# Attention node stage: logits and shares of all node tiles made at once, table bias as a product with ones, copied out by ScalarE

## The edit

Logits, weights and shares are made once for all 52 tiles, before the pipeline over chunks, from one table `att` that is loaded in four parts and from transposes that are all made first. The bias of the table becomes the first of three matmuls into the same PSUM columns (ones of one row times the bias row), the copy out of PSUM goes from VectorE to ScalarE, between ScalarE's exponential and its deviations, and the weights are loaded after the first chunk's data. TensorE no longer waits for the weights at the start of the stage. Waits on `share_done` by chunk become waits on `sums_done` by chunk.

```diff
...
     W2 = 2 * HEADS
     DEEP = 3
     with Phase(nc, "n2") as ph:
-        w, mean_b = ph.sb("w", [P, KH, D]), ph.sb("mean_b", [P, D])
+        PARTS = 4
+        w, mean_b = ph.sb("w", [P, KH, D]), ph.sb("mean_b", [1, D])
         X, H, neg, O = (pair_of(ph, n, [P, CT, D]) for n in ("X", "H", "neg", "O"))
         hT = pair_of(ph, "hT", [P, KH, CN])
-        att = pair_of(ph, "att", [P, CT, W2])
-        both_l, both_w = (pair_of(ph, n, [P, 2, CT, HEADS]) for n in ("both_l", "both_w"))
-        top, den = (pair_of(ph, n, [P, CT, HEADS]) for n in ("top", "den"))
+        att = ph.sb("att", [P, NT, W2])
+        both_l, both_w = (ph.sb(n, [P, 2, NT, HEADS]) for n in ("both_l", "both_w"))
+        top, den = (ph.sb(n, [P, NT, HEADS]) for n in ("top", "den"))
         agg = ph.sb("agg", [P, CT * HEADS, HID])
         stats, mv = pair_of(ph, "stats", [P, CT, 6]), pair_of(ph, "mv", [P, CT, 2])
         std, rstd, shift = (pair_of(ph, n, [P, CT]) for n in ("std", "rstd", "shift"))
         ps = ph.ps("psU", DEEP * CT * D)
         psU = [ps[:, r * CT * D:(r + 1) * CT * D] for r in range(DEEP)]
         psd = ph.ps("psd", 1024)
-        dd_of = lambda n: psd[:, n % 2 * 512:n % 2 * 512 + CT * W2].rearrange("p (t n) -> p t n", n=W2)
+        dd = psd[:, 0:NT * W2].rearrange("p (t n) -> p t n", n=W2)
         S = ph.sem
-        w_in = S("w_in")
-        att_in, h_in, x_in, x_stored, o_stored = ([S(f"{n}{p}") for p in range(2)]
-                                                  for n in ("att_in", "h_in", "x_in", "x_stored", "o_stored"))
+        w_in, att_in = S("w_in"), S("att_in")
+        h_in, x_in, x_stored, o_stored = ([S(f"{n}{p}") for p in range(2)] for n in ("h_in", "x_in", "x_stored", "o_stored"))
+        sums_done = S("sums_done")
         back_done, link_l, l_done, w_done = S("back_done"), S("link_l"), S("l_done"), S("w_done")
         link_w, share_done, link_h, h_done = S("link_w"), S("share_done"), S("link_h"), S("h_done")
         neg_done, exp_done, link_x, x_done = S("neg_done"), S("exp_done"), S("link_x"), S("x_done")
...
 
             @block.sync
             def _(sp):
-                sp.dma_start(w[:, :, :], by_half(dram["mean_w"])).then_inc(w_in, 16)
-                sp.dma_start(mean_b[:, :], on_all(dram["mean_b"], D)).then_inc(w_in, 16)
+                for q in range(PARTS):
+                    part = NT // PARTS
+                    sp.dma_start(att[:, q * part:(q + 1) * part, :],
+                                 dram["att_tab"][q * part * P:(q + 1) * part * P, :].rearrange("(t p) n -> p t n", p=P)
+                                 ).then_inc(att_in, 16)
+
+                def weights_in():
+                    sp.dma_start(w[:, :, :], by_half(dram["mean_w"])).then_inc(w_in, 16)
+                    sp.dma_start(mean_b[:, :], on_all(dram["mean_b"], D, 1)).then_inc(w_in, 16)
+
                 sp.dma_start(dram["deg_row"][:, :], acc[W2:W2 + 1, KH, 0:NP]).then_inc(deg_out, 16)
 
                 def loads(n):
                     p = n % 2
-                    after(sp, share_done, n - 1)
-                    sp.dma_start(att[p][:, :, :], node_rows(dram["att_tab"], n)).then_inc(att_in[p], 16)
                     after(sp, link_x, n - 1)
                     sp.dma_start(H[p][:, :, :], node_rows(dram["tab1"][:, 0:D], n)).then_inc(h_in[p], 16)
                     after(sp, norm_done, n - 1)
...
                 def step(new, mid, old):
                     if new is not None:
                         loads(new)
+                    if new == 0:
+                        weights_in()
                     if mid is not None:
                         residual_out(mid)
 
...
             def _(act):
                 act.preload_act_table_set(EXP_LN)
 
-                def weights(n):
-                    act.wait_ge(l_done, n + 1)
-                    after(act, h_done, n - 1)
-                    nc.scalar.activation(both_w[n % 2][:, :, :, :], both_l[n % 2][:, :, :, :], ACT.Exp).then_inc(w_done, 1)
+                act.wait_ge(l_done, 1)
+                nc.scalar.activation(both_w[:, :, :, :], both_l[:, :, :, :], ACT.Exp).then_inc(w_done, 1)
 
                 def negative(n):
                     act.wait_ge(h_done, n + 1)
...
                         last = nc.scalar.activation(flat[:, lo:hi], psU[n % DEEP][:, lo:hi], ACT.Relu)
                     last.then_inc(hT_done, 1)
 
+                def table(n):
+                    act.wait_ge(mm_done, n + 1)
+                    flat = O[n % 2][:, :, :].rearrange("p t n -> p (t n)")
+                    for lo, hi in BANKS:
+                        last = nc.scalar.activation(flat[:, lo:hi], psU[n % DEEP][:, lo:hi], ACT.Copy)
+                    last.then_inc(o_done, 1)
+
                 def step(new, mid, old):
                     if old is not None:
                         normalize(old)
                         relu(old)
                     if mid is not None:
                         negative(mid)
-                    if new is not None:
-                        weights(new)
+                        exponential(mid)
+                    if old is not None:
+                        table(old)
                     if mid is not None:
-                        exponential(mid)
                         deviations(mid)
 
                 unrolled(step)
 
             @block.vector
             def _(dve):
-                dve.wait_ge(w_in, 32)
-
-                def logits(n):
-
-                    ch = Chain(dve, link_l, n * 3)
-                    l, dd, p = both_l[n % 2], dd_of(n), n % 2
-                    dve.wait_ge(att_in[p], 16 * (n // 2) + 16)
-                    nc.vector.tensor_tensor(l[:, 0, :, :], att[p][:, :, 0:HEADS], att[p][:, :, HEADS:W2], ALU.add)
-                    dve.wait_ge(back_done, n + 1)
-                    ch.link(nc.vector.tensor_tensor(l[:, 1, :, :], dd[:, :, HEADS:W2], att[p][:, :, HEADS:W2], ALU.add))
+                def logits():
+
+                    ch = Chain(dve, link_l)
+                    l = both_l
+                    dve.wait_ge(att_in, 16 * PARTS)
+                    nc.vector.tensor_tensor(l[:, 0, :, :], att[:, :, 0:HEADS], att[:, :, HEADS:W2], ALU.add)
+                    dve.wait_ge(back_done, 1)
+                    ch.link(nc.vector.tensor_tensor(l[:, 1, :, :], dd[:, :, HEADS:W2], att[:, :, HEADS:W2], ALU.add))
                     ch.link(nc.vector.scalar_tensor_tensor(out=l[:, :, :, :], in0=l[:, :, :, :], scalar=0.2,
                                                            in1=l[:, :, :, :], op0=ALU.mult, op1=ALU.max))
-                    ch.link(nc.vector.tensor_tensor(top[p][:, :, :], l[:, 0, :, :], l[:, 1, :, :], ALU.max))
+                    ch.link(nc.vector.tensor_tensor(top[:, :, :], l[:, 0, :, :], l[:, 1, :, :], ALU.max))
                     nc.vector.tensor_tensor(l[:, :, :, :], l[:, :, :, :],
-                                            top[p][:, :, :].unsqueeze(1).to_broadcast([P, 2, CT, HEADS]),
+                                            top[:, :, :].unsqueeze(1).to_broadcast([P, 2, NT, HEADS]),
                                             ALU.subtract).then_inc(l_done, 1)
 
-                def shares(n):
-
-                    ch = Chain(dve, link_w, n * 3)
-                    w, d, dd = both_w[n % 2], den[n % 2], dd_of(n)
-                    dve.wait_ge(w_done, n + 1)
+                def shares():
+
+                    ch = Chain(dve, link_w)
+                    w, d = both_w, den
+                    dve.wait_ge(w_done, 1)
                     ch.link(nc.vector.tensor_tensor(d[:, :, :], dd[:, :, 0:HEADS], w[:, 1, :, :], ALU.mult))
                     ch.link(nc.vector.scalar_tensor_tensor(out=d[:, :, :], in0=d[:, :, :], scalar=1e-16,
                                                            in1=w[:, 0, :, :], op0=ALU.add, op1=ALU.add))
                     ch.link(nc.vector.reciprocal(d[:, :, :], d[:, :, :]))
                     nc.vector.tensor_tensor(w[:, :, :, :], w[:, :, :, :],
-                                            d[:, :, :].unsqueeze(1).to_broadcast([P, 2, CT, HEADS]),
+                                            d[:, :, :].unsqueeze(1).to_broadcast([P, 2, NT, HEADS]),
                                             ALU.mult).then_inc(share_done, 1)
+                    dve.wait_ge(share_done, 1)
 
                 def attention(n):
 
                     heads = H[n % 2][:, :, :].rearrange("p t (h n) -> p (t h) n", n=HID)
-                    of_head = lambda j: both_w[n % 2][:, j, :, :].rearrange("p t h -> p (t h)")
-                    dve.wait_ge(share_done, n + 1)
+                    of_head = lambda j: both_w[:, j, n * CT:(n + 1) * CT, :].rearrange("p t h -> p (t h)")
+                    dve.wait_ge(sums_done, n + 1)
                     dve.wait_ge(h_in[n % 2], 16 * (n // 2) + 16)
                     after(dve, h_done, n)
```

(43 more changed lines are left out.)

## The program it belongs to

```python
def _gat_conv(x, src, dst, W, att_src, att_dst, bias, heads, out_dim, concat):
    n = x.shape[0]
    h = (x @ W.T).reshape(n, heads, out_dim)
    a_s = jnp.sum(h * att_src, axis=-1)
    a_d = jnp.sum(h * att_dst, axis=-1)
    logits = jax.nn.leaky_relu(a_s[src] + a_d[dst], NEG_SLOPE)
    m = jax.ops.segment_max(logits, dst, num_segments=n)
    e = jnp.exp(logits - m[dst])
    den = jax.ops.segment_sum(e, dst, num_segments=n)
    alpha = e / (den[dst] + 1e-16)
    out = jax.ops.segment_sum(alpha[:, :, None] * h[src], dst, num_segments=n)
    ...
x = x + jax.nn.elu(_gat_conv(h, ...))
h = jnp.maximum(_layernorm(x, axis=-1), 0.0)
...
    h = x @ W + b        # third layer, "table" in the kernel
```

## Baseline

| what | value |
|---|---|
| time, median of 3 runs | 5638.23 us (5638.05 to 5642.96) |
| profiled execution: time, span | 5638.71 us, 5636.7 us |
| busy over the span: PE, DVE, ACT, POOL | 71%, 64%, 36%, 60% |
| node stage of the attention layer | about 2841 to 3032 us of the span |
| in its 167 us from 2845.9 on: PE, DVE, ACT busy | 103.5, 139.4, 71.3 us |
| in the same: granted TensorE clock per 12.5 us | 0.59 to 1.00 of full |

### One profiled run, no edit

One profiled execution on the slowest core, in us unless ns is written; L12 is line 12 of the kernel. 1 busy time (PEld: TensorE's weight loads), 2 busy tenths in 40 slices (PEclk: granted clock), 3 DMA queues, 4 the chain that ended last, 5 costly groups with the idle time before them and its releaser, 6 DMA issues. The chain is left out here.

```text
span 5636.7 us, 87058 instructions
## 1 busy us (share of the span) xinstructions
PE 4029.2 (71%) x23237; PEld 3362.8 (60%) x23237; DVE 3608.6 (64%) x8141; ACT 2034.3 (36%) x3850; POOL 3407.9 (60%) x3508
## 2 busy tenths in 40 slices
PE   5999999999877888888866555555553333333893
PEld 4888888888657888888855555555553333332231
DVE  5999999999656788878875444444453333333673
ACT  3666666666326555555533000000030000000670
POOL 2777777777117677767503777777647777776003
PEclk8999999999987888989977777777775555555796
DMA  6333333333235555555444333333341111111243
GB/s 205 104 104 104 104 102 104 102 104 104 83 107 133 122 129 127 128 125 127 101 136 114 105 106 106 105 105 106 101 134 27 27 27 26 27 27 25 79 114 105
DMA packets 425362, 552.77 MB, mean 98 GB/s; under 512 B 201213, under 2 KB 290441, under 8 KB 425033
## 3 DMA queue, kind: packets, MB, share of 16 engines
q0 software_dynamic: 154960, 381.85, 25.0%
q1 hardware_dynamic: 270074, 167.05, 11.1%
HBM read 496.48 MB, written 58.92 MB: 99 GB/s over the span
## 5 line engine op out<-in xcount | busy, mean ns | idle before, releaser
L1888 POOL DMA_INDIRECT l_rows<-tmp_tab,src_sb x1664 | 1573.1, 945 | 517.0 <-issue 499.7
L2001 PE MATMUL l_psa<-l_sel,l_rows 128*128 128x128 f32 (+1 forms) x4992 | 994.4, 375 | 1074.0 <-DVE l_sel L1900 812.4
L2001 PEld LDWEIGHTS l_psa<-l_sel,l_rows 128*128 128x128 f32 (+1 forms) x4992 | 874.8, 247 | 1193.5 <-DVE l_sel L1900 902.3
L1914 DVE TENSOR_TENSOR acc<-acc,l_psa 128x256 f32 (+1 forms) x1664 | 584.0, 351 | 1238.3 <-PE l_psa L2001 1068.2
L503 POOL DMA_INDIRECT l_rows<-tmp_tab,l_idx x832 | 882.7, 1061 | 376.2 <-issue 253.0
L1166 POOL DMA_INDIRECT l_rows<-tmp_tab,src_sb x832 | 791.4, 951 | 328.9 <-issue 235.8
L801 PE MATMUL l_psw<-l_fw,l_ssp 128*128 128x256 f32 x3328 | 763.7, 383 | 0.0
L801 PEld LDWEIGHTS l_psw<-l_fw,l_ssp 128*128 128x128 f32 x3328 | 616.4, 190 | 154.2 <-issue 77.3
L1486 PE MATMUL l_psa<-l_sel,l_rows 128*128 128x128 f32 x3328 | 603.1, 310 | 56.8 <-DVE acc L1386 55.6
L1486 PEld LDWEIGHTS l_psa<-l_sel,l_rows 128*128 128x128 f32 x3328 | 509.5, 219 | 73.9 <-DVE acc L1386 61.8
L1386 DVE TENSOR_TENSOR acc<-acc,l_psa 128x384 f32 x832 | 460.3, 553 | 104.8 <-DVE acc L1379 10.0
(11 more groups left out here) (324 smaller groups left out, 5920.5 us busy)
## 6 DMA issues: line engine op xcount, KB each, us to landing
l_rows<-tmp_tab,src_sb POOLq DMA_INDIRECT x2496
l_edge<-in_edge_t SPq DMA_DIRECT2D x104, 256.0 KB
tmp_x<-n_X SPq DMA_DIRECT2D x39, 512.0 KB
n_X<-in_x SPq DMA_DIRECT2D x26, 512.0 KB
tmp_tab<-n_O POOLq DMA_DIRECT2D x26, 512.0 KB
l_rows<-tmp_tab,l_idx POOLq DMA_INDIRECT x832
l_rel_b<-tmp_rel_row SPq DMA_DIRECT2D x52, 256.0 KB, 3.6
l_win<-tmp_att_tab SPq DMA_DIRECT2D x832, 8.0 KB
```

What stands on the lines that cost most here:

```text
L1888: nc.gpsimd.indirect_dma_start(out=rows[g % ROWS][:, t, :], out_offset=None, in_=table[:, :], in_offset=bass.IndirectOffsetOnAxis(ap=sh["s ...
L1914: nc.vector.tensor_tensor(a, a, p, ALU.add).then_inc(added, 1)
L2001: last = nc.tensor.matmul(by_tile(g)[0:n, t, k * P:(k + 1) * P], rows[b][:, t, f:f + n], sel[b][:, t, :], start=True, stop=True)
```

## On the chip

New time over old: 1.0177, so slower.

The changed kernel takes 5741.93 us (median of 8 runs, 5732.06 to 5744.86) against 5640.03 us of the kernel before (8 runs): ratio 1.0177, 95% interval 1.0166 to 1.0188. It is slower by 1.8%. The profiled spans are 5738.9 and 5636.7 us, 102.2 us apart.

What follows compares the result with a forecast made beforehand. VectorE was taken to pace the node stage, then a loop through TensorE's product and ScalarE's copy. Chunks +15 to +24, front +10 to +16, last product +2 to +3: +27 to +43 us, likeliest 5670 us, range 5644 to 5700.

Steps and rivals of the forecast that it cites:

- a mix of clocks nearer full than before: TensorE clock in the node stage's chunk loop: between half and full, 13.7 to 14.5 us per chunk, +15 to +24 us over twelve.
- The case in which the clock stays at half: Node stage's chunk loop with TensorE at half clock: product 10.0 us, slower transposes, 17.5 us per chunk.
- the step from a busier TensorE to a faster clock: Node stage of the attention layer: TensorE will be idle less, so its clock mix is taken nearer full.
- The half-clock price of the product: Chunk's product on TensorE at half clock, with half as many matmuls again: 6.66 x 1.5 = 10.0 us.
- the full-clock chunk: Chunk loop with TensorE at full clock: normalize to relu, relu, product, copy, deviations, shift and gaps, 12.1 us in all.
- The loop that the change was said to close: Per chunk, ScalarE copies the table after the product, then makes deviations that VectorE's shift and next normalize await: 12.1 us at full clock.
- VectorE as the pace of a chunk: Node stage paced by VectorE at 12.47 us per chunk; the change removes about 3 us of logits and shares, 1.26 us table add.
- The front: Start of the node stage, before the chunk loop: grows by +10 to +16 us through later att and longer steps.
- The delay by att: Stage start: att comes whole, thirteen times the 32 KB piece that lands in 5.3 us, landing some 8 us later.
- The steps after it: Stage start after att lands: steps thirteen times as long, near 10 us where 2.5 stood, reciprocal about 2.8 us.
- The end: End of the node stage: the last product is exposed and adds 2 to 3 us.
- The sum: Chunk loop, front and last product together: +27 to +43 us, likeliest 5670 us.

## Looking back

### Why the prediction had the direction right and the size wrong

**The main cause of the outcome.** The bias is added by a matmul with a single row, four times per chunk, between matmuls with 128 rows. With it the granted TensorE clock stays at 0.50 (1.2 GHz) from the first product to the last, and each change of row count exposes a weight load. The product takes 12.6 us per chunk where it took 3.72 to 6.69, ScalarE's copy waits for it in all thirteen chunks, and twelve chunks take 227.9 us in place of 149.7 (19.7 us each once the pipeline is full). With the same bias spread over 128 rows, same place and columns, the clock was 0.79, twelve chunks took 163.0 us in place of 227.9, and the kernel took 5663.65 us: ratio 1.0043 to the kernel before in place of 1.0177. So some 1.3% of the 1.8% is the one-row form. Without any bias matmul the kernel took 5645.66 us, ratio 1.0004.

**The clock: the step that failed.** The prediction took a mix of clocks nearer full than before, because TensorE would be idle less, and 13.7 to 14.5 us per chunk. It was idle less (84% busy, before 66%, in part because the slower clock makes the same work last longer) and the clock was lower, 0.50 against 0.79. The case in which the clock stays at half was worked out, 17.5 us per chunk, and then left out of the range; measured were 19.7. What failed is the step from a busier TensorE to a faster clock, whatever its matmuls are. With the one-row matmuls of a chunk put in one piece ahead of the full ones the clock was 0.79 and the kernel took 5678.42 us; in that run 3.79 us of one-row matmuls without a gap left the clock at 0.50, and it rose after another 3.5 us, of full ones, 7.2 us into the product; with the bias over 96 or 128 rows, or none, it rose 3.0 to 6.2 us into the first product. So one-row work counts as busy in the profile and did not bring the clock up. Whether the gaps at each change of row count also hold it down stays open. The Trainium skill, "TensorE: Matmul & The Clock Gate", section "What's actually happening", says that the clock is set by how busy TensorE has been recently. By busy time as this profile counts it the traces do not follow that: 84% busy got half the clock, 71% busy with the bias over 128 rows got 0.79.

**The half-clock price of the product: too small.** The prediction had 6.66 x 1.5 = 10.0 us. At the half clock a tile takes 2.56 us with the bias over 96 rows and 3.15 us with 32 rows or one, a difference of 0.59 us per tile, 2.4 us per chunk: 12.6 us in place of 10.2. The trace shows it as 0.65 us of idle before each weight load where the row count changes. This accounts for the error of the half-clock chunk, 19.7 in place of 17.5 us: the rest of the loop was priced 17.5 - 10.0 = 7.5 us and measured 19.7 - 12.6 = 7.1. The scaling by the number of matmuls held only for matmuls of like row count: over 128 rows at the full clock the twelve took 5.45 us, forecast 5.6. (The terms of the full-clock chunk add up to 12.0 us and not to the 12.1 that was written, which changes nothing.) The Trainium skill, same page, section "Why this matters for your kernels", says that a matmul over 32 rows takes the same time as one over 128. Where one-row matmuls follow one another the trace agrees: at the half clock an instruction of 512 columns starts 0.85 us after the one before, and two of 256 columns over 96 rows take 0.85 us to the next matmul's start. Between full matmuls 32 rows take longer: 1.14 us from the start of the bias matmul to the next matmul's.

**The loop that the change was said to close.** The prediction said that ScalarE's copy, put ahead of the deviations, closes a loop through the product. The loop was there: VectorE's shift already stood behind the table add, which needs the product. And the move to ScalarE is no loss: without the bias matmul twelve chunks took 143.8 us with ScalarE's copy and 149.4 us with VectorE's add. The loop came to bind because the product grew to 12.6 us: the wait of VectorE's shift for ScalarE came to 95.5 us in total, against 9.8 us without the bias matmul.

**VectorE as the pace of a chunk.** The prediction read VectorE as the limit and about 3 us of logits and shares as time taken from the path. With the batching alone twelve chunks took 149.4 us in place of 149.7. VectorE works for the middle chunk only after ScalarE's exponential, which stands behind ScalarE's normalize and relu of the oldest chunk; its wait for it grew from 3.0 to 41.6 us in total while the logits and shares, with 16.4 us of waiting for their own exponential, went. The work that was removed had filled a gap.

**The front: right in kind, too large in size.** Forecast was +10 to +16 us; the first attention came 7.0 us later in the span. The delay by att, the table that is now loaded whole, was overestimated: the first logits start at 2847.86 in place of 2846.39 us, 1.5 us later and not 8. From the first issue of att to these logits it takes 6.5 us where it took 3.2, but att is now issued first, at 2841.37 and not behind the weights at 2843.15, which the estimate left out. The steps after it take 9.9 us, near the 10 forecast, the reciprocal 2.75 us of them, forecast 2.8; but they replace 2850.80 - 2846.39 = 4.4 us and not the 2.5 that the prediction took off, so they add 5.5 us. With the batching alone the whole kernel took 5648.85 us, ratio 1.0009 (1.0000 to 1.0019): the front is nearly all that batching does.

**The end.** Forecast was +2 to +3 us for the last product; the stretch from the last attention to the end of the last copy grew by 13.3 us, since two chunks are worked off there, each with a 12.6 us product where the last two took 6.3 and 6.6.

**The sum.** Forecast +27 to +43 us, measured 98.5 us in the stage: front 7.0, twelve chunks 78.2, end 13.3.

### What to carry to other kernels

A matmul with few rows is not priced by its columns alone when it stands between full ones: look at the granted clock and at the weight loads of the trace before and after. A bias matmul of one row can be spread over all partitions (1/128 in each row of the left operand, the bias on every partition), which here was worth 1.3%; but in a loop that waits for TensorE even that form costs: 5663.65 us against 5645.66 us with no bias matmul, and 5648.85 us with the bias added by VectorE on the way out of PSUM. Before work is taken from an engine, find what ends its next wait: work that stands in a gap is free, and batching it in front of a pipeline puts it on the path.

### What was not expected of the hardware

- With matmuls of 1 or 32 rows between matmuls of 128, TensorE was granted 0.50 of its clock for over 200 us while it was busy 84% of the time. With 96 or 128 rows it was granted 0.78 and 0.79, busy 71% of the time.
- The same one-row columns in one piece ahead of the full matmuls left the clock at 0.79: the order, not the amount, made the difference.
- Few rows do not bring the clock up even without a gap: 3.79 us of one-row matmuls and 5.68 us of transposes over 16 rows (of 16 columns each) ran at 0.50 to their end. The clock rose 7.2 and 9.1 us after their start, each time behind another 3.5 us of work over 128 rows; in first products with at least 96 rows in every matmul it rose 3.0 to 6.2 us after the start.
- A change between 1 or 32 rows and 128 rows exposes the weight load, together 0.59 us per tile at the half clock (3.15 against 2.56 us); a change between 96 and 128 rows exposes none. Whether such breaks alone, between matmuls that all have 128 rows, hold the clock down is not shown.
